# Causal attention stages of a hybrid block: unit stages with stretches between them become one stream of head quads

### Which function is being tuned?

```python
x = x + attn_a(layernorm(x))    # 3 scales, each a causal attention of 16 heads of 8
x = x + ffn(layernorm(x))       # 6 layers: windowed attention and a gated ffn
x = x + attn_b(layernorm(x))    # one causal attention of 16 heads of 8, with ALiBi
x = x + ffn(layernorm(x))

def causal(x, Wq, Wk, Wv, Wo):              # one scale, all 1024 keys
    q, k, v = heads(x @ Wq), heads(x @ Wk), heads(x @ Wv)
    s = where(key > query, -inf, q @ k.T * scale)
    e = exp(s - max(s))
    return merge(e @ v / (sum(e) + 1e-6)) @ Wo
# attn_a: each scale has biases and its own layer norm; the three results, side by
# side, go through Wout (128 x 384) and one more layer norm
```

### Which lines change?

`causal` is written anew as one block without loops. Every engine goes through rounds `g`; in round `g` PE, DVE and ACT do the first pass of quad `g`, the second pass of quad `g - 2`, and up to twelve *pieces* of all other work at fixed places (`side_at`). Quads count through all units of the stage: 24 in a, 8 in b. Rounds run from -4 to 4U + 5 for U units.

- Operands have 64 rows a head and lie in halves of the partitions: quads 0 and 1 of a unit in rows 0 to 63, quads 2 and 3 in rows 64 to 127. Rows in use are 48 (54 in stage b) in the first pass and 3 more in the second. `qs[i]` and `ks[i]` are 128 x 8 heads x 1024. They aren't zeroed.
- The first pass is cut into 38 items of one bank each (512 columns, or 384 in eight of them): one DVE maximum each, into `pm`, and one maximum over three of those in the end. The second pass has 36 items of exactly 512 columns, each one exponential. Either uses three banks in turn. A diagonal item begins with a mask of four heads, 512 columns.
- PE issues the matmuls of a first item and a second item in turn; they stand in opposite halves.
- The values of a quad are multiplied in 10 groups of items (`GROUPS`), each one group behind its exponentials; `pt` has three buffers.
- Pieces use bank 7 one after the other: project (4 a unit), value (2), maxima (4), weigh (8, of three DVE instructions each), turn (2), leave (2), mean (2), var (1), spread (2), join (2), and mean2, var2, spread2 for the last scale of stage a.
- q and k are split by ACT (copies) and POOL (subtracts). POOL also splits the maxima.
- SP writes the parts, and stacks a unit in two halves of 12 transfers: the first half of unit i + 1 in the round that begins unit i, the second two rounds on. It places the maxima of each quad in three rows.

```diff
+def first_items():
...
+    single = [[(j, qt, 0, CH, False, 0)] for qt in (4, 5, 6, 7) for j in range(4)]
...
+    diag = [[(j, qt, qt * P, P, True, P * j) for j in range(4)] for qt in range(QT)]
...
+            def side_at(g, s):
+                i, q = divmod(g, 4)
...
+                if s == 1:
+                    return ("maxima", g - 1, 0) if 0 <= g - 1 < 4 * U else None
+                if q == 0:
+                    if s in (0, 2):
+                        what, u, x = "join", i - 2, s // 2
+                    elif s in (3, 4, 5, 6):
+                        what, u, x = "project", i + 1, s - 3
...
+                        for g in STEPS:
+                            i, q = divmod(g, 4)
+                            place_maxima(g - 1)
+                            if q == 0:
+                                write_parts(i + 1)
+                                stack(i + 1, 0)
+                            elif q == 1:
+                                next_out_weights(i - 1)
+                            elif q == 2:
+                                next_weights(i + 2)
+                                stack(i + 1, 1)
...
+                        def scores(g, n):
...
+                                if N1 >= 3:
+                                    pe.wait_ge(s1_free, N1 - 2)
+                                diag1 = first[0][4]
+                                if diag1:
+                                    nc.tensor.matmul(ps[:, bank1, :], identb[:], mask_q[:].unsqueeze(1).to_broadcast([P, 4, P]),
+                                                     start=True, stop=False, skip_group_check=True)
...
+                            for x in range(max(len(first), len(second))):
+                                if x < len(first):
+                                    j, qt, k0, w, _, at1 = first[x]
+                                    ins = nc.tensor.matmul(ps[:, bank1, at1:at1 + w], qs[par][rows, h0 + j, qt * P:(qt + 1) * P],
+                                                           ks[par][rows, h0 + j, k0:k0 + w], start=not diag1, stop=True, skip_group_check=diag1)
...
+                                if x < len(second):
+                                    j, kt, q0, w, _, at2 = second[x]
+                                    ins = nc.tensor.matmul(ps[:, bank2, at2:at2 + w], ks[par2][rows2, h2 + j, kt * P:(kt + 1) * P],
+                                                           qs[par2][rows2, h2 + j, q0:q0 + w], start=not diag2, stop=True, skip_group_check=diag2)
...
+                        def beside(what, u, x):
+                            number = order[what, u, x]
+                            if number:
+                                pe.wait_ge(side_free, number)
...
+                        for g in STEPS:
+                            for n in range(len(FIRST)):
+                                scores(g, n)
+                                if n == 2:
+                                    values(g - 3, len(GROUPS) - 1)
+                                for k in range(len(GROUPS) - 1):
+                                    if n == GROUPS[k + 1][1] - 1:
+                                        values(g - 2, k)
+                                if n % 3 == 1 and n < 36 and side_at(g, n // 3):
+                                    beside(*side_at(g, n // 3))
...
+                        for g in STEPS:
+                            for n in range(len(FIRST)):
+                                largest(g, n)
+                                if n % 3 == 2 and n < 37 and side_at(g, n // 3):
+                                    beside(*side_at(g, n // 3))
+                            gather_maxima(g)
```

More of the change, by code:

```diff
@@ L51 @@
 COMBO_K = [0, 1, 2, 0, 1, 0]
[L52 to L82, removed]
-    return out
@@ L87 @@
+FIRST = first_items()
+SECOND, GROUPS = second_items()
+GROUP_OF = [k for k, (lo, hi) in enumerate(GROUPS) for _ in range(lo, hi)]
 PLAN = (("causal", "a"), ("layers", 0), ("causal", "b"), ("layers", 1))
@@ L281, in causal @@
                 cols2 = lb("cols2", [P, 3])
[L282 to L289, removed]
+                bvb = lb("bvb", [P, 2, P])
@@ new lines, in causal, with half, norms @@
+                split = [sem(f"c_split{n}") for n in range(4)]
+                weight_step, squared, rstd_done, diag_done, normed, joined = (
+                    sem("c_" + n) for n in ("weight_step", "squared", "rstd_done", "diag_done", "normed", "joined"))
+                side = ps[:, 7, :]
+                def half(c):
+                    return slice(c * CH, (c + 1) * CH)
+                def norms(what, u):
+                    return u + u // SCALES + (1 if what.endswith("2") else 0)
@@ L341, in _ @@
[L341 to L380, removed]
+                        def exponentials(g, n):
+                            if not 0 <= g < 4 * U:
+                                return
+                            N2 = len(SECOND) * (4 * u0 + g) + n
+                            k = GROUP_OF[n]
+                            K = len(GROUPS) * (4 * u0 + g) + k
+                            if n == GROUPS[k][0] and K >= 3:
+                                act.wait_ge(values_done, K - 2)
+                            act.wait_ge(s2_ready, N2 + 1)
+                            nc.scalar.activation(pt[:, K % 3, n - GROUPS[k][0], :], ps[:, 3 + N2 % 3, :], ACT.Exp).then_inc(s2_free, 1)
@@ new lines, in part @@
+                        def part(u, x, n):
+                            a, c = divmod(x, 2)
+                            I = u0 + u
+                            if n == 0:
+                                if c == 0 and I:
+                                    act.wait_ge(part_out[a], 16 * I)
+                                act.wait_ge(side_free, order["project", u, x] + 1)
+                                nc.scalar.activation(parts[:, a, 0, half(c)], qkf[:, x % 2, :], ACT.Copy).then_inc(split[0], 1)
+                            else:
+                                act.wait_ge(split[1], 4 * I + x + 1)
+                                nc.scalar.activation(parts[:, a, 1, half(c)], rest[:, x % 2, :], ACT.Copy).then_inc(split[2], 1)
@@ new lines, in _ @@
+                        for g in STEPS:
+                            for n in range(len(FIRST)):
+                                if n < len(SECOND):
+                                    exponentials(g - 2, n)
+                                if n == 5:
+                                    take_out(g - 3, 1)
+                                elif n == 16:
+                                    take_out(g - 2, 0)
+                                if n % 3 == 2 and n < 37:
+                                    before = side_at(g, n // 3 - 1) if n >= 3 else None
+                                    if before and before[0] == "project":
+                                        part(*before[1:], 1)
+                                    if side_at(g, n // 3):
+                                        beside(*side_at(g, n // 3))
@@ L711, in layers @@
+                        for g in STEPS:
+                            for s in range(12):
+                                one = side_at(g, s)
+                                if one and one[0] == "maxima":
+                                    split_maxima(one[1])
+                                elif one and one[0] == "project":
+                                    split_projected(one[1], one[2])
+                            quad_values(g - 1)
         def layers(call):
```

781 lines of the change are left out of this document (436 added, 345 removed).

### What did one profiled run look like?

How to read it: one execution, slowest core, us unless ns; L and a number is a source line. 1 busy time by engine, 2 the same in 40 slices (tenths; PEclk the granted TensorE clock), 3 DMA queues, 4 the chain that set the end, 5 groups by cost and what they waited for, 6 DMA issues and landing times. The chain is left out here.

```text
span 5600.5 us, 128202 instructions
## 1 busy us (share of the span) xinstructions
PE 4727.6 (84%) x48610; PEld 2816.1 (50%) x48610; DVE 3790.5 (68%) x5402; ACT 3328.5 (59%) x5608; POOL 2137.8 (38%) x1085
## 2 busy tenths in 40 slices
PE   1596597698699999999999934977999999999997
PEld 0232243243366666666666612334666666666664
DVE  1764465471588888888888626616888888888884
ACT  0154364366277777777777610654777777777774
POOL 2000000000366565656565320005655656565651
PEclk6798798899699999999999967997999999999998
DMA  4102202200000000000000031000000000000000
GB/s 78 14 13 26 38 2 37 37 1 1 29 9 9 14 9 14 9 14 9 14 9 6 1 57 21 1 29 9 9 2 18 6 18 6 14 9 14 9 6 9
DMA packets 67925, 88.13 MB, mean 16 GB/s; under 512 B 20608, under 2 KB 42236, under 8 KB 66812
## 3 DMA queue, kind: packets, MB, share of 16 engines
q1 hardware_dynamic: 67408, 80.92, 7.3%
HBM read 66.49 MB, written 13.63 MB: 14 GB/s over the span
## 5 line engine op out<-in xcount | busy, mean ns | idle before, releaser
L679 DVE TENSOR_REDUCE a_nm<-ps 128x128 f32 (+7 forms) x768 | 558.5, 755 | 376.5 <-PE ps L632 361.3
L903 PE MATMUL ps<-l_wqk,l_xa 128*128 128x512 f32 x1536 | 766.8, 623 | 46.8 <-DVE l_rs L1349 40.1
L1010 PE MATMUL ps<-l_yb,l_mh 128*128 128x256 f32 x3072 | 710.1, 381 | 0.0
L699 ACT ACTIVATE a_pt<-ps 128x512 f32<-128x512 f32 (+3 forms) x1152 | 509.0, 501 | 331.7 <-PE ps L649 251.5
L1306 POOL TENSOR_TENSOR l_pn<-l_pe,l_rl 128x1024 f32<-128x1024 f32 x192 | 365.2, 1902 | 616.7 <-DVE l_rl L1387 613.8
L1010 PEld LDWEIGHTS ps<-l_yb,l_mh 128*128 128x128 f32 x3072 | 564.5, 190 | 71.5 <-issue 2.4
L1150 ACT ACTIVATE l_sq<-ps 128x1024 f32<-128x1024 f32 x384 | 389.8, 1015 | 316.6 <-PE ps L903 316.6
L628 PE MATMUL ps<-a_ks,a_qs 128*128 x1152 | 322.6, 342 | 271.3 <-DMA a_ks<-scratch 218.8
L601 POOL COPY a_vq<-a_vrow 128x256 f32 x24 | 9.6, 400 | 1306.7 <-PE ps L660 692.1
L1349 DVE TENSOR_TENSOR l_rs<-ps,l_tab 128x512 f32<-128x512 f32 x768 | 491.0, 681 | 0.0
L1289 POOL TENSOR_TENSOR l_rc<-l_rc,l_rs 128x1024 f32<-128x1024 f32 x192 | 451.6, 2352 | 44.4 <-DVE l_rs L1349 44.4
(11 more groups left out here) (215 smaller groups left out, 9315.8 us busy)
## 6 DMA issues: line engine op xcount, KB each, us to landing
l_wqk<-in_lWqkv SPq DMA_DIRECT2D x24, 512.0 KB, 3.8
scratch<-a_ot SPq DMA_DIRECT2D x12, 768.0 KB, 4.7
a_qs<-scratch SPq DMA_DIRECT2D x36, 256.0 KB
a_ks<-scratch SPq DMA_DIRECT2D x36, 256.0 KB
l_wvt<-in_lWvT SPq DMA_DIRECT2D x12, 512.0 KB, 4.8
l_wo<-in_lWo SPq DMA_DIRECT2D x12, 512.0 KB, 7.0
l_w<-in_lW SPq DMA_DIRECT2D x12, 341.0 KB, 2.9
scratch<-b_ot SPq DMA_DIRECT2D x4, 768.0 KB, 13.9
```

The lines of the kernel that those rows point to most:

```text
L679: nc.vector.tensor_reduce(nm[:, bass.ds(quad * 32 + j * QT + qt, 1)], flat1[:, 0:P * (qt + 1)], AX.X, ALU.max, negate=True).then_inc(s1_fr ...
L699: nc.scalar.activation(pt[:, x % 2, j, 0:w], ps[:, S2_BANKS[seen2 % (3 if now else 6)], 0:w], ACT.Exp).then_inc(s2_free, 1)
L903: last = nc.tensor.matmul(ps[:, x, :], xa[:, u, o:o + P], wqk[:, a * INNER + x * CH:a * INNER + (x + 1) * CH], start=True, stop=True)
L1010: last = nc.tensor.matmul(ps[:, 6, 0:2 * P], mh[:, h, :], yb[:, n % 2, h, :], start=h == 0, stop=h == LH - 1, skip_group_check=True)
```

### How fast was the old version?

| | us |
|---|---|
| three runs: median (lowest to highest) | 5601.84 (5597.76 to 5603.36) |
| profiled execution, its own time | 5602.33 |
| its span, first to last instruction | 5600.5 |
| PE busy in the span | 4727.6 (84%) |
| DVE busy | 3790.5 (68%) |
| ACT busy | 3328.5 (59%) |
| POOL busy | 2137.8 (38%) |

### What happened to the run time?

The edit saved 9.0% of the run time.

The changed kernel takes 5098.27 us (four runs, 5096.27 to 5103.52) where the kernel before took 5599.8 beside it: ratio 0.9105, 95% interval 0.9089 to 0.9121. 5020 was forecast; the time lies in the range given, 78 us above the forecast. The profiled execution has a span of 5101.7 us.

A forecast was written before the change was run, and what follows sets the result against it. Transfers and serial small work bound about half of the causal stages' time, PE the pair stages. Fixed terms of 425 us plus 28 rounds of 33 make 1349 against 1930.5, 581 less than 5602: forecast 5020, range 4850 to 5225.

The forecast's parts named there:

- a change of use: PE in paired rounds: each switch of the array's shape costs 0.12 us, 50 a round in the mean, 6.0 us.
- the hold for the maxima: Early in each causal stage: the maxima's rows, queued behind a half stack, come some 9 us late, once a stage.
- start, to the first scores: Start of each causal stage: first scores 65 us after the stage began; in stage a at 71, where they were at 163.2.
- two rounds, first pass alone: First two rounds of each causal stage: 21.5 us and pieces, 26 each, 52 a stage.
- paired rounds (22 and 6) and hold: One quad's first pass beside another's second: 22T in stage a, 6T in b, T = 33 us, plus 9 a stage.
- two rounds, second pass alone: Two rounds before each causal stage's tail: 22 us each, as the 22.16 of before, 44 a stage.
- tail: End of each causal stage: 24 pieces one after the other in a, 62 us; 12 pieces in b, 23 us.
- third rival: Paired rounds: PE stays at the lower clock (1.2 GHz), stopped at each item; T = 64, 5889 us; chance 0.04.
- T: Length of one paired round: DVE 28, PE 32, plus 1, so 33 us; 30 to 36 gives 4937 to 5105.
- The tie: Paired rounds: PE may not start a piece before DVE has emptied the bank of the piece before; 1 us added.
- The first rival: Paired rounds: DVE is the bound if row-half changes cost little; T = 28.6, 4897 us; chance 0.20.
- The second rival: Paired rounds: halves don't overlap, or changes cost double; PE 38 to 39, T = 39, 5189 us; chance 0.20.

The follow-up runs named there:

- partner matmuls: Changed kernel plus, in rounds with one pass alone, a same-width matmul on constants in the other 64 rows beside each score: 5078.51 us.
- the earlier copies: Changed kernel with ScalarE's two copies out of the values' bank placed two exponentials earlier: 5037.65 us, ratio 0.8991 to the kernel before.
- the two combinations: Changed kernel with matmuls on constants in the idle half of lone rounds, plus either the new item order (5092.14 us) or copies out two exponentials earlier (5052.35 us).
- the last combination: Changed kernel with copies out two exponentials earlier, plus full-array f32 matmuls while PE waits for each causal stage's first stack: 5039.09 us.

### Why the prediction came out as it did

The mechanism was right: transfers hidden, PE the bound of paired rounds, the halves overlapping, a change of use at 0.1 us. The forecast was 78 us short. By the terms of the sum (us, forecast and measured; the hold for the maxima counts with the paired rounds, and the second passes end with the last copy out):

| term | a: forecast | a: measured | b: forecast | b: measured |
|---|---|---|---|---|
| start, to the first scores | 65 | 59.8 | 65 | 63.3 |
| two rounds, first pass alone | 52 | 61.0 | 52 | 61.0 |
| paired rounds (22 and 6) and hold | 735 | 771.8 | 207 | 183.4 |
| two rounds, second pass alone | 44 | 70.8 | 44 | 65.7 |
| tail | 62 | 65.7 | 23 | 24.4 |
| sum | 958 | 1029.1 | 391 | 397.8 |

*Lone rounds: the mis-sized term, 66 of the 78 us.* 22 us came from a second pass alone in the earlier trace rows, and 26 from VectorE's reduces in the earlier trace rows; both stretches had run at 1.00 and 0.85 with all 128 rows in use. I took the durations and not the level they were measured at. On 64 rows the first passes began at half clock and stayed there, and the second passes fell to it at the stop for the copy. My third rival had named the lower clock and set it in the paired rounds, where it stayed away (0.97); in the run with both passes in one half it came there too. The partner matmuls and the earlier copies show the term's cause: with either, the same second passes take 50 to 55 us. The 44 isn't reached even then, because PE itself is busy 46.67 of the 51.42 us, 23.3 a quad where the earlier trace rows had 20.62; in the kernel with maxima and exponentials halved, also at 1.00, it was still 50.2.

*T.* The mean over all 28 rounds was 34.1 us (955.2 / 28), with the forecast's hold counted in 33.6. That is partly luck: 33 was one number for both stages, but in b, which has no norms before its output, a round is 30.6, in a 35.1, and 24 us too much in b hide part of 37 too little in a. PE's own share was right, 31.7 us a round in a (696.66 / 22) for 32.0, and so was VectorE's, 27.3 for 28; in the longer round that is 78% busy, where 85 was to be seen. The tie was priced at 1 us and measured 3.4 (771.80 - 696.66, over 22). Part of it I had not looked for: the copy out that ScalarE does in the middle of its exponentials, about 1 us in a round without pieces. The norm rounds' table loads were allowed 0.7 a quad; leaving out the square root gives 2.6 in each of five of the 22 rounds, 0.6 a quad. What holds PE for the other 1.9 us of a round without pieces is partly ScalarE's speed, as halving its columns shows, and otherwise open.

*Changes of use.* 0.12 was right to 0.02, and 50 a round holds (49.6 in the mean of stage a, 46.2 in b, counted by the matmuls' shapes in the trace). By the Trainium skill (TensorEngine Tiling (Array Packing), Tiling Modes, Key Properties) a change of mode drains the engine; the traces agree for bf16 score pairs against full-array masks as well, with 0.10 to 0.11 us from start to start. The first rival (VectorE, T = 28.6) needed these changes to be nearly free, and VectorE's halving refutes it.

*The second rival* came near in its price at full clock (6 us a round; 35.78 against 30.87 is 4.9) and was far too low in its sum, 5189 against 5538.95.

*Start and transfers.* First scores at 66.2 us for 71. No wait for stacks but the first. The 9 us for the maxima did not come: the first paired round took 29.96 us where the next took 28.91.

### What carries over to other kernels?

Take a duration from a trace together with the clock and the rows that it ran with; a stretch that is to run with half the array alone needs its own price. On the busiest engine, look for the one stop of a microsecond: moved two instructions ahead, a copy on ScalarE gave as much as leaving out half of its exponentials' columns (spans of 5037.5 and 5037.2), 35 of its 64 us in lone rounds that then kept their clock. And an engine that heads the list of waits is the bound only if its rounds shorten when it is made faster.

### What did the runs show of the hardware?

- In rounds with one pass alone, being busy gave the clock back late or not at all: with first passes alone on 64 rows PE was busy 96% and stayed at 0.50 (1.2 GHz) for 57 us; with matmuls in the other half too it was granted 0.76 to 0.82 (0.68 and 0.70 in the second such round of the two combinations). In the second passes alone it came back to 1.00 after 17 to 27 us of nearly unbroken work at 0.50.
- The level could hold on 64 rows where PE came in at full clock: 1.00 over 51.4 us, with stops of up to 0.6. With stops of 1.08 us and no partner matmuls it fell in both stages of all six kernels with such stops (the kernel after, and those with both passes in one half, other masks, another item order, halved maxima or no square root). But it also fell in a kernel whose longest stop there was 0.65 us, so no length of stop is shown to be safe.
- In all three kernels with partner matmuls the two layers stages behind them, themselves unchanged, took 15 to 19 us longer together than in the kernel after, partly in waits that end on nothing the trace shows. The cause is open: the matmuls added in the last combination did not do it.
